# Row store in SyncE's queue and shared-expert products in pieces, in a macaron block with 64 experts

**Profiler page.** How to read it: one execution, slowest core, us unless ns; L and a number is a source line. 1 busy time by engine, 2 the same in 40 slices (tenths; PEclk the granted TensorE clock), 3 DMA queues, 4 the chain that set the end, 5 groups by cost and what they waited for, 6 DMA issues and landing times.

```text
span 476.8 us, 9911 instructions
## 1 busy us (share of the span) xinstructions
PE 421.7 (88%) x3424; PEld 261.9 (55%) x3424; DVE 291.9 (61%) x1129; ACT 224.3 (47%) x599; POOL 135.8 (28%) x354
## 2 busy tenths in 40 slices
PE   3889589999997986989999899998979889999996
PEld 1335255566664544566666666666633546656655
DVE  6193124344347778899999999996749123444444
ACT  6330011111114757899999999997652011111110
POOL 2001333344300034354453444520000531443400
PEclk9999789999998996899999999999999989999999
DMA  8999357999979001986006000004021647999952
GB/s 261 368 385 377 132 204 268 391 345 335 335 197 129 0 1 64 366 300 90 3 1 88 4 2 2 1 3 154 30 89 34 213 153 245 342 351 340 350 177 88
DMA packets 27636, 86.01 MB, mean 180 GB/s; under 512 B 6723, under 2 KB 16580, under 8 KB 23492
## 3 DMA queue, kind: packets, MB, share of 16 engines
q1 hardware_dynamic: 20288, 78.03, 50.0%
q0 software_dynamic: 2560, 4.21, 3.0%
q10 hardware_dynamic: 4740, 3.15, 2.1%
HBM read 80.92 MB, written 4.46 MB: 179 GB/s over the span
## 4 chain that ended last, share of the span: by engine, by line
PE 57%; DVE 18%; ACT 15%; DMA 7%; issue 2%; DVEq 0%; POOLq 0%; ACTq 0%
PE bank L812 12%; PE bank L781 10%; DMA rows<-xn 5%; ACT scratch L988 5%; DVE scratch L1078 4%; ACT scratch L986 4%; PE bank L798 4%; PE bank L801 4%; PE bank L723 4%; PE bank L714 3%; DVE scratch L1076 3%; PE bank L1187 3%; PE bank L770 3%; PE bank L289 2%; PE bank L1175 2%; ACT at_probsT L978 2%
## 5 line engine op out<-in xcount | busy, mean ns | idle before, releaser
L1175 PE MATMUL bank<-ident,scratch 128*128 128x128 f32 x384 | 67.7, 288 | 16.4 <-ACT at_probsT L978 12.4
L485 POOL DMA_INDIRECT ff_xg<-rows,ff_gather_index x32 | 32.1, 1004 | 166.1 <-PE bank L770 80.0
L812 PE MATMUL bank<-ff_y,ff_select 128*128 128x256 f32 x512 | 75.1, 291 | 0.0
L558 ACT ACTIVATE ff_y<-bank,ff_slot_weight 128x256 fp32r<-128x256 f32 x32 | 15.2, 474 | 115.0 <-PE bank L801 115.0
L812 PEld LDWEIGHTS bank<-ff_y,ff_select 128*128 128x128 f32 x512 | 64.6, 190 | 2.3 <-issue 1.1
L988 ACT ACTIVATE scratch<-scratch,at_neg_max 128x256 f32<-128x256 f32 x128 | 63.4, 496 | 0.0
L1175 PEld LDWEIGHTS bank<-ident,scratch 128*128 128x128 f32 x384 | 40.6, 143 | 38.2 <-ACT scratch L988 16.9
L1078 DVE CUSTOM_DVE_ANT_0 scratch<-bank,spare,at_neg_offset 128x256 f32<-128x256 f32 x128 | 61.2, 478 | 0.1
L664 DVE TENSOR_TENSOR ff_h<-bank,ff_gsilu 128x176 f32<-128x176 f32 x32 | 10.9, 341 | 71.2 <-ACT ff_gsilu L550 71.2
L986 ACT ACTIVATE scratch<-scratch,at_neg_max 128x128 f32<-128x128 f32 x128 | 50.3, 393 | 7.5 <-DVE at_neg_max L1078 4.3
L1076 DVE CUSTOM_DVE_ANT_0 scratch<-bank,spare,at_neg_offset 128x128 f32<-128x128 f32 x128 | 44.2, 346 | 11.2 <-PE bank L1164 11.2
(11 more groups left out here) (142 smaller groups left out, 683.2 us busy)
## 6 DMA issues: line engine op xcount, KB each, us to landing
w_gu<-in_w_gu SPq DMA_DIRECT2D x24, 1408.0 KB, 13.1
w_lo<-in_w_lo SPq DMA_DIRECT2D x24, 512.0 KB, 13.5
spare<-in_w_gu SPq DMA_DIRECT2D x4, 1408.0 KB, 11.5
scratch<-in_w_gu SPq DMA_DIRECT2D x4, 1408.0 KB, 10.6
w_hi<-in_w_hi SPq DMA_DIRECT2D x24, 192.0 KB, 15.4
spare<-bias_rows_dram SPq DMA_DIRECT2D x32, 128.0 KB, 5.2
spare<-in_w_lo SPq DMA_DIRECT2D x4, 512.0 KB, 12.5
rows<-xn ACTq DMA_DIRECT2D x2, 1024.0 KB, 15.0
```

The lines of the kernel that those rows point to most:

```text
L812: ins = pe.matmul(sums(t), select[:, n % 2, t * P:t * P + P], y[:, n % 2, part, :], start=False, stop=(n == NC - 1), skip_group_check=True)
L1175: ins = pe.transpose(probs_banks[a][:, j * P:j * P + P], work[:, (2 * p + a) % 8, j * P:j * P + P], m.ident[:, :])
```

**Starting point.**

| | before |
|---|---|
| median of 3 runs | 477.27 us |
| profiled execution, its own time | 478.8 us |
| span of its trace | 476.8 us |
| TensorE busy | 421.7 us (88%) |
| VectorE busy | 291.9 us (61%) |
| ScalarE busy | 224.3 us (47%) |
| mean granted TensorE clock | 0.971 |
| transfers of SyncE's queue (q1) | 78.03 MB, 50.0% of 16 engines |
| store of the normalised rows, share of the chain that ended last | 5% |

**Reference program.**

```python
def _moe_infer(x, gate_w, w_gate, w_up, w_down):
    scores = softmax(x @ gate_w.T)                     # [1024, 64]
    topk_w, topk_i = top_k(scores, 6)
    ...                                                # the first 32 tokens of each expert: buf [64, 32, 256]
    g = einsum('ech,ehi->eci', buf, w_gate)            # i = 176
    u = einsum('ech,ehi->eci', buf, w_up)
    y = einsum('eci,eih->ech', silu(g) * u, w_down)
    return (y[flat_i, slot] * (flat_w * valid)[:, None]).reshape(T, K, H).sum(axis=1)

def _L0_ffn_ref(x, ...):
    shared = silu(x @ sw_gate) * (x @ sw_up) @ sw_down # 256 x 352, 352 x 256
    return _moe_infer(x, ...) + shared

x = x + 0.5 * _L0_ffn_ref(_layernorm(x))
x = x + _L0_attn_ref(_layernorm(x))
x = x + 0.5 * _L0_ffn_ref(_layernorm(x))
```

**Patch.** The store of the normalised rows moves from ScalarE's queue to SyncE's, behind the first chunk's weights (in the second feed-forward behind chunk 4) and ahead of those of chunks 1 to 4. The store of the probabilities moves to SyncE's queue too, behind chunk 4. Chunk 5 is issued when the first gather has landed (`gathered[0]`) and no longer when the slots are known. The small tables of the attention and its weights are loaded later. ScalarE issues its two stores of zeros before it normalises. TensorE waits for each half of a turned tile group instead of for both. The shared expert's products are cut in halves and set elsewhere: `shared_up(1)` half ahead of the order's transposes, half of `shared_down(0)` ahead of the slot products, half of `shared_up(4)` behind the first chunk's rows, half of `shared_up(5)` and of `shared_down(1)` behind `hidden`. The order on ScalarE and VectorE follows.

```diff
...
                 sp.dma_start(m.sh_down[0:SH[2], 2, :], w.sw_down[2 * P:IS, :]).then_inc(small_loaded, 16)
+                load_expert_chunk(sp, w, m.slots[0], weights_loaded[0], 0)
+            else:
+                sp.wait_ge(*spare_free)
+                load_expert_chunk(sp, w, slots[4], weights_loaded[4], 4)
+            sp.wait_ge(s.xn_ready, NT)
+            sp.dma_start(row_tiles, m.xn[:, :, :]).then_inc(rows_stored, 16)
+            if first:
+                for n in range(1, KEPT + 1):
+                    load_expert_chunk(sp, w, slots[n], weights_loaded[n], n)
+            sp.wait_ge(probs_ready, 1)
+            sp.dma_start(probs_tiles, probs[:, :, :]).then_inc(probs_stored, 16)
+            sp.wait_ge(gathered[0], 16)
+            load_expert_chunk(sp, w, slots[5], weights_loaded[5], 5)
+            if first:
                 sp.dma_start(m.rope_cos[:, :, :, :].rearrange("p t q c -> p (t q c)"), w.rope_cos)\
...
                 sp.dma_start(m.bias_rows[:, P:2 * P], w.bias_reversed).then_inc(rows_loaded, 16)
-                first_chunks(sp, w, m, weights_loaded)
-            if last:
-                sp.wait_ge(*spare_free)
-            load_expert_chunk(sp, w, slots[4], weights_loaded[4], 4)
-            sp.wait_ge(slots_psum, 1)
-            load_expert_chunk(sp, w, slots[5], weights_loaded[5], 5)
-            if first:
-                w_qkv, w_o = attention_weights(m)
-                sp.dma_start(w_qkv, w.w_qkv.rearrange("(c p) n -> p c n", p=P)).then_inc(attention_loaded, 16)
-                sp.dma_start(w_o, w.w_o.rearrange("(c p) n -> p c n", p=P)).then_inc(attention_loaded, 16)
 
...
                                  m.bias_rows[:, :].unsqueeze(1).to_broadcast([NH, COPIES, 3 * P])).then_inc(bias_stored, 16)
+                if first and n == RING + 4:
+                    w_qkv, w_o = attention_weights(m)
+                    sp.dma_start(w_qkv, w.w_qkv.rearrange("(c p) n -> p c n", p=P)).then_inc(attention_loaded, 16)
+                    sp.dma_start(w_o, w.w_o.rearrange("(c p) n -> p c n", p=P)).then_inc(attention_loaded, 16)
             if first:
...
                     act.dma_start(m.x[:, t, :], x_tiles[t]).then_inc(x_loaded[t], 16)
-                norm_tiles_scalar(act, m, s)
                 act.wait_ge(zeros_ready, 2)
                 act.dma_start(w.rows[T:T + 1, :], m.zeros[0:1, :]).then_inc(zero_row_stored, 16)
-                act.dma_start(w.probs[T * E:(T + 1) * E, :].rearrange("(a e) o -> a (e o)", a=1), m.zeros[0:1, 0:E]).then_inc(zero_row_stored, 16)
-            act.wait_ge(s.xn_ready, NT)
-            act.dma_start(row_tiles, m.xn[:, :, :]).then_inc(rows_stored, 16)
+                act.dma_start(w.probs[T * E:(T + 1) * E, :].rearrange("(a e) o -> a (e o)", a=1), m.zeros[0:1, 0:E])\
+                   .then_inc(zero_row_stored, 16)
+                norm_tiles_scalar(act, m, s)
             for half in range(2):
...
                    .then_inc(logits_sb, 1)
-            act.wait_ge(shifted_ready, 1)
-            act.activation(probs[:, :, :], probs[:, :, :], ACT.Exp).then_inc(expl_ready, 1)
-
             def shared_silu(k):
...
 
-            for k in range(5):
+            shared_silu(0)
+            act.wait_ge(shifted_ready, 1)
+            act.activation(probs[:, :, :], probs[:, :, :], ACT.Exp).then_inc(expl_ready, 1)
+            for k in range(1, 5):
                 shared_silu(k)
-                if k == 2:
-                    act.wait_ge(probs_ready, 1)
-                    act.dma_start(probs_tiles, probs[:, :, :]).then_inc(probs_stored, 16)
 
...
 
+            shared_hidden(0)
             vec.wait_ge(order_psum, 1)
...
             vec.tensor_reduce(esum[:, :], probs[:, :, :], AX_X, ALU.add).then_inc(esum_ready, 1)
-            shared_hidden(0)
             vec.wait_ge(esum_ready, 1)
             vec.reciprocal(rsum[:, :], esum[:, :]).then_inc(rsum_ready, 1)
+            shared_hidden(1)
             first_eight(1)
...
                               ALU.mult).then_inc(probs_ready, 1)
-            shared_hidden(1)
             first_eight(2)
+            shared_hidden(2)
             first_eight(3)
-            shared_hidden(2)
             vec.wait_ge(slots_psum, 1)
...
             shared_hidden(3)
-            shared_hidden(4)
 
...
             take_rows(0)
+            shared_hidden(4)
             for n in range(NC):
...
                     take_rows(n + 1)
-                if n == 0:
-                    shared_hidden(5)
                 if n > 0:
...
                 take_hidden(n)
+                if n == 0:
+                    shared_hidden(5)
             select_tokens(NC - 1)
...
                 cols = slice(part * P, part * P + SH[part])
-                if k == 4:
-                    pe.wait_ge(token_ready, 1)
-                    pe.wait_ge(logits_sb, 2)
-                elif k >= 2:
-                    pe.wait_ge(sh_hT_ready, k if k == 5 else k - 1)
+                if k in (2, 3) and which[0] == 0:
+                    pe.wait_ge(sh_hT_ready, k - 1)
                 for i in which:
+                    if k == 4 and i == 0:
+                        pe.wait_ge(token_ready, 1)
+                    if k == 5:
+                        pe.wait_ge(*((sh_silu_ready, 5), (sh_hT_ready, 5))[i])
                     weights, to = (m.sh_gate, m.sh_up)[i], sh_up_banks[k][i]
...
 
-            def shared_down(half):
+            def shared_down(half, tiles=range(4)):
                 pe.wait_ge(sh_hT_ready, 3 * half + 3)
-                for t in range(4):
+                for t in tiles:
                     for part in range(3):
...
                                         skip_group_check=True)
-                ins.then_inc(sh_y_psum, 1)
+                if tiles[-1] == 3:
+                    ins.then_inc(sh_y_psum, 1)
 
...
                 turn_normed(pe, m, s, half)
-                pe.wait_ge(s.xnT_act, 2 * half + 2)
                 if first and half == 0:
...
                 for c in range(KC):
+                    pe.wait_ge(s.xnT_act, 2 * half + c + 1)
                     ins = pe.matmul(bank[half][0:E, :], m.gate[:, c, :], m.xnT[:, c, half * 512:half * 512 + 512],
...
             shared_up(0, (1,))
+            shared_up(1, (0,))
             pe.wait_ge(order_ready, 1)
...
             ins.then_inc(order_psum, 1)
-            shared_up(1)
+            shared_up(1, (1,))
             shared_up(2)
             shared_up(3)
+            shared_down(0, (0, 1))
+            pe.wait_ge(logits_sb, 2)
             pe.wait_ge(first_ready, CAP // 8)
...
             ins.then_inc(slots_psum, 1)
-            shared_down(0)
-            shared_up(4)
+            shared_down(0, (2, 3))
+            shared_up(4, (0,))
 
...
             rows_in(0)
+            shared_up(4, (1,))
             for n in range(NC):
...
                 if n == 0:
-                    shared_up(5)
+                    shared_up(5, (0,))
                 if n == 1:
-                    shared_down(1)
+                    shared_down(1, (0, 1))
                 if n >= 2:
...
                 hidden(n)
+                if n == 0:
+                    shared_up(5, (1,))
+                if n == 1:
+                    shared_down(1, (2, 3))
                 if n >= 2:
...
```

**Estimate beforehand.** The prediction took the late-landing row store (25.55 us) to hold up the first feed-forward's gather. Gains of 9 us at chunk 1, 1 us at the second shared down product and 4 us in the second feed-forward made 14: 463.3 us, range 458.5 to 470.

**Outcome.** The kernel now needs 2.7% less time.

| | before | changed |
|---|---|---|
| median of 4 runs, one chip | 476.63 us | 464.98 us |
| lowest to highest | 474.23 to 477.66 us | 460.94 to 466.93 us |
| ratio, 95% interval | | 0.9726 (0.9682 to 0.9769) |
| profiled execution, its own time and span | 478.8, 476.8 us | 464.51, 462.5 us |
| mean granted TensorE clock | 0.971 | 0.981 |

The kernel is 2.7% faster by the ratio of the runs, 2.4% by the two medians. The last two rows of the table split the 14.3 us between the two traces: 8.3 us in the first feed-forward (150.13 against 141.87), none in the attention (191.0 us both times), 6.1 us in the second feed-forward (135.7 against 129.6 us).

What follows compares the result with a forecast made beforehand.

Steps and rivals of the forecast that it cites:

- A transfer ends last, and with the store ahead of chunks 1 to 4 the gather waits for the routing alone.: First feed-forward: the row store would land before the slots are known, so the gather starts near 41 us instead of 45.26.
- I take 4 us for the gather instead of 6.58.: First feed-forward's first gather: with chunk 5 held back it meets an emptier queue, 4 us instead of 6.58.
- Half of the down product ahead of the slots costs 1.6 us.: Routing: half of the shared down product, 2.7 us, stands ahead of the slot products, which come about 1.6 us later.
- Chunk 1 near 54 us, and 1 us more at the second shared down product.: First feed-forward: chunk 1's first product starts near 54 instead of 63.05 us, 9 us, plus 1 us from a vanished wait.
- Part of the gain may be lost to late weights.: Loop behind the start: transfers nearly full, 6.1 us per chunk at best, so late weights may take an unsized part.
- 4 us net in the second feed-forward.: Second feed-forward: later slots cost 1.6 us, shorter gather and filled waits give more, 4 us net gain.

**Why the prediction was right in total and only in part in its cause.**

**The main cause of the gain.** Two things of about equal weight made it: the first gather of each feed-forward runs without a bulk load beside it, since chunk 5 is held back until that gather has landed, and the halved shared products fill the time around it. The hold alone, on the kernel before, shortened the gather from 6.58 to 2.99 us and the first feed-forward by 6.1 us; the kernel took 471.11 instead of 478.21 us (ratio 0.987). The new order of products, put on top of all changed transfers, gave another 2.3 us in the first feed-forward and 4.5 in the second (ratio 0.990 without it, 0.973 with it). With the hold alone taken out of the changed kernel it took 471.26 us (ratio 0.985).

The early store counts too, but only in the first feed-forward and only with the new order of products. These are the times at which the attention began in four kernels with that order, 150.13 us before the change:

| | chunk 5 issued at the slots | chunk 5 held until the gather has landed |
|---|---|---|
| store late, in ScalarE's queue | 148.63 us | 144.83 us |
| store early, in SyncE's queue | 143.89 us | 141.87 us |

(The kernel with neither also has the rest of SyncE's old order.) The store is worth 4.7 us without the hold and 3.0 with it, the hold 3.8 and 2.0: each makes up for much of the other. In the second feed-forward, without the hold, the first rows came 36.9 us after the first transposes with the late store and 37.2 with the early one. With the old order of products the early store and the other changed transfers added nothing to the hold (144.13 against 144.03 us), as TensorE was busy until 46.68 us anyway. The smaller parts of the change (the wait for each half of a turned group, the earlier stores of zeros, the later small tables) were not timed alone.

**"A transfer ends last, and with the store ahead of chunks 1 to 4 the gather waits for the routing alone."** As a description this was right: the store took 5.8 us instead of 25.55, and the gather started at 40.3 us, 0.7 us sooner than the 41 predicted. As the cause it is half of the story. The prediction read the longest piece of the chain, the store's 25.55 us, as what had to go, and saw in the gather's own 6.58 us only a small second term. But a late store need not be paid in full: with the store put back late and all else changed, chunk 1 began 3.2 us later than in the changed kernel, out of 8.5 gained, since the later gather met an empty queue and took 2.90 us. The attention began 3.0 us later. By the times that kernel was no slower all the same (463.98 us, ratio 0.969 with 0.9659 to 0.9726, against 0.9682 to 0.9769); in its trace the second feed-forward, which has the early store, was 1.7 us shorter at a clock that stayed up, and why it stayed up is open.

**"I take 4 us for the gather instead of 6.58."** Mis-sized in both feed-forwards. In the first it took 5.55 us, since it was issued while chunk 4 still landed; issued 1 us later, with the early store in ScalarE's queue, it took 3 us. In the second, where nothing else was under way, the first gather was issued at 363.64 us and its rows turned at 366.80, so it took at most 3.2 us.

**"Half of the down product ahead of the slots costs 1.6 us."** The mechanism is there: VectorE waited 2.1 us for the slot products, and they follow straight on the 2.86 us of products. What the prediction left out is what TensorE did before them: it had run out of work 1.9 us earlier. In the second feed-forward the granted clock fell to 0.50 (1.2 GHz) right behind this idle time, and the 2.86 us became 4.20 (us, PE, PEld, DVE, ACT, POOL, granted clock, DMA share, GB/s):

```profile
360.00:362.00 2.00, 2.00 (x9) 1.06 (x10) 0.00 (x0) 0.00 (x0) 0.00 (x0) 0.50 0.00 0
```

So the size was off in both feed-forwards. In the first the slot products ran at 38.56 instead of 38.06 us, and at 37.23 with the changed transfers and the old order of products: 0.5 to 1.3 us. In the second they ran 29.1 us after its first transposes instead of 26.9, 2.2 us; with the store of the first feed-forward late, where the clock stayed up, it was 27.7, 0.9 us.

**"Chunk 1 near 54 us, and 1 us more at the second shared down product."** Chunk 1 began at 54.5 us instead of 63, chunk 2 at 62.8 instead of 73.5: 10.7 us against the 10 of the sum.

**"Part of the gain may be lost to late weights."** The prediction said so and left it out of the sum. It was 2.23 us of waits ahead of the last three chunks, so the first feed-forward ended 8.3 us sooner instead of 10.7. With the loop 10 us earlier and the same supply of some 350 GB/s, the slack that the weights had was probably used up; that was not tested. Loading the attention's 1 MB earlier left 1.37 us of the waits, releasing chunk 5 earlier 1.57 us, and the kernel before with the hold alone had 1.44 us; what they hang on stays open.

**"4 us net in the second feed-forward."** It was 6.1 us in the trace. Of these 3.3 are the hold of chunk 5, since with it taken out the rows came 37.2 us after the first transposes instead of 33.9. In the old order of products such a hold had nothing to give there: with the changed transfers alone TensorE was busy until 36.3 us, as before. Only with the products moved out of its way does the early gather count. Some 1.6 of the 6.1 us may be the clock alone: with the old order of products and the changed transfers the second feed-forward was that much shorter than before, with its rows as late, and its chunk 1 ran in 1.41 instead of 2.17 us.

**The total.** 14 us were predicted and 14.3 us lie between the two traces; the times say 11.7 us by the medians and 13.1 us by the ratio. The loss to late weights, left out of the sum, and the second feed-forward's larger gain went against each other. The sum came out by luck, by terms that cancelled, and the cause named, the store, carries only a part of the gain.

**What to carry to other kernels.**

When a long transfer and a short one that depends on it end a stage together, ask of the short one what it shares the engines with at the time it runs: holding back for 7 us a bulk load that nobody needs yet gave by itself as much (ratio 0.987) as that hold, a store that lands 25 us sooner and the other changed transfers together (0.990). Moving work behind a wait pays only if the wait ends soon; if TensorE goes idle first, the moved work can run at half clock (3.41 instead of 1.72 us). Two parts that look separate should be timed apart and together: 0.990 and 0.992 made 0.973, where the product is 0.982. And two causes of one wait should be taken out one by one and both, as in the table of four above: each alone hid much of the other.

**What the hardware showed.**

A transfer's queue decides its share. The 1 MB store took 25.4 us from ScalarE's queue and 5.8 us from SyncE's, issued at the same time with the same four chunks issued behind it. From ScalarE's queue it shared the engines with SyncE's weights packet by packet: from 20 to 32 us the queues moved 611 and 610 packets, of 1.0 and 6.4 KB. Over the whole store it was 1040 packets (1.05 MB) beside 1356 (8.35 MB). The Trainium skill states the rule on its page "DMA: Bandwidth & Descriptors", in the section "Queues, rings and completion order": each engine takes turns between the queues that have work for it, a whole packet at a time. The 611 and 610 packets agree with it. Strict turns from the start would make the store take about 20 us, an estimate from these packets and some 370 GB/s; in the first 7.3 us it moved 167 packets beside 415, and the traces don't show why.

GpSimd's gather also depends on what runs beside it. The first one took 6.58, 6.79 and 6.98 us with chunk 5 under way at full rate, and 2.90 and 2.99 us with that load held back and nothing else under way; its own size was the same 128 rows of 1 KB.

The granted clock doesn't answer alike to the same idle time. With the new order of products TensorE waited 1.9 us ahead of the first half of the shared down product in both feed-forwards. In the first the clock stayed at 1.00 (12 products in 2.86 us). In the second it fell to 0.50 in five traces of six (4.13 to 4.54 us) and stayed at 1.00 in the sixth (2.86 us).
